# Reflectors multiplied up in the merges' root loops, and a last stage with x as the weight and its groups overlapped

## The diff under test

The reflectors' block factors no longer wait for the eigenvectors. Their Gram matrices, the squaring rounds, and the product of all four blocks into one 512x512 matrix are cut into small steps (`reflector_steps`) that TensorE and ScalarE take in the root loops of levels 1 to 4, after the third turn and ahead of `off`. In level 4's root loop this product is also multiplied onto the fourth turn's input `vt2`, and so the fourth turn yields U itself. The back-transformation after the last level is gone; 16 transposes give U's transpose.

In the last stage `x` is the weight of the first product, straight from `xs`, and its result is already the transposed form, so the copies and transposes of `x` go; W1 is applied after U with four wide matmuls in place of sixteen narrow ones. The next group's first product is put between the W1 and W2 products of the present one. The layer norm works on four batch elements of one row tile at a time, as each tile's last product ends, and the scaling and the store of a group follow during the next. Loops are unrolled.

```diff
+def reflector_steps():
+
+    low = range(NT - 1, 0, -1)
+    steps = {lv: [] for lv in range(len(LEVELS))}
+    steps[1] = [("gram", p) for p in range(NT)] + [("start", p) for p in range(NT)]
+    for r in range(6):
+        steps[2 if r < 3 else 3] += [("square", p) for p in range(NT)] + [("grow", p) for p in range(NT)]
+    steps[3] += [("across", p) for p in range(NT)] + [("block", p) for p in range(NT)]
+    for pb in low:
+        steps[4] += [("front", pb)] + [("apply", pb, t) for t in range(pb, NT)]
+    steps[4] += [("front", 0)] + [("finish", t) for t in range(NT)]
+    steps[4] += [("flip", t) for t in range(NT)] + [("merge", t) for t in range(NT)]
+    return steps
...
+        flatpair = pair[:].rearrange("p k s -> p (k s)")
+        mrows = (flatpair[:, 0:N], flatpair[:, N:2 * N], vyrow[:], scrow[:])
...
-            with sp.Fori(0, GROUPS) as i:
-                sp.wait_ge(b_done, i + 1)
+            for g in range(GROUPS):
                 for t in range(NT):
-                    sp.dma_start(out[bass.ds(4 * i, 4), t * P:(t + 1) * P, :].rearrange("b p d -> p b d"), xs[:, bass.ds(4 * i, 4), t, :]).then_inc(s_out, 16)
+                    sp.wait_ge(b_done, NT * g + t + 1)
+                    sp.dma_start(out[4 * g:4 * g + 4, t * P:(t + 1) * P, :].rearrange("b p d -> p b d"), xs[:, 4 * g:4 * g + 4, t, :]).then_inc(s_out, 16)
             sp.wait_ge(s_out, 16 * NT * GROUPS)
...
+            for p in range(NT):
+                pool.wait_ge(refl_sb, R_BASE[1] + p + 1)
+                pool.tensor_tensor(lap[:, p, P:2 * P], lap[:, p, 0:P], ltm[:, 0, 0:P], ALU.mult).then_inc(refl_low, 1)
...
+            def reflectors(lv):
+
+                for n, step in enumerate(REFLECTORS[lv]):
...
+                    act.wait_ge(refl_ps, R_BASE[lv] + n + 1)
+                    b = bank[4 + p]
+                    if what == "gram":
+                        m = act.activation(lap[:, p, 0:P], b[:, 0:P], ACT.Copy, scale=taus[:, 1, p:p + 1])
+                    if what == "start":
+                        act.activation(lap[:, p, 0:P], b[:, 0:P], ACT.Copy)
+                        m = act.activation(lap[:, p, 2 * P:3 * P], b[:, 2 * P:3 * P], ACT.Copy)
+                    if what == "square":
+                        m = act.activation(lap[:, p, 0:2 * P], b[:, 0:2 * P], ACT.Copy)
+                    if what == "grow":
+                        m = act.activation(lap[:, p, 2 * P:3 * P], b[:, 2 * P:3 * P], ACT.Copy)
+                    if what == "across":
+                        m = act.activation(mrows[p][:, p * P:], b[:, p * P:], ACT.Copy, scale=taus[:, 0, p:p + 1])
+                    if what == "block":
+                        m = act.activation(mrows[p][:, p * P:], b[:, p * P:], ACT.Copy, scale=-1.0)
+                    if what == "front":
+                        m = act.activation(junk[:, p * P:], bank[4][:, p * P:], ACT.Copy)
+                    if what == "apply":
+                        m = act.activation(vcols[:, step[2], p * P:], bank[4 + step[2]][:, p * P:], ACT.Copy)
+                    if what == "finish":
+                        m = act.activation(lap[:, p, :], b[:], ACT.Copy)
+                    if what == "flip":
+                        m = act.activation(vt[:, p, :], b[:], ACT.Copy)
+                    if what == "merge":
+                        m = act.activation(vt2[:, p, :], b[:], ACT.Copy)
+                    m.then_inc(refl_sb, 1)
...
                 copy_vt(lv, n, "turn2", vt)
                 copy_vt(lv, n, "turn3", vt2)
+                reflectors(lv)
...
 
-            act.wait_ge(u_ready, 1)
-
-            with act.Fori(0, GROUPS) as i:
+            for t in range(2):
+                act.wait_ge(un_ps, t + 1)
+                act.activation(vt2[:, t, :], bank[4 + t][:], ACT.Copy).then_inc(un_sb, 1)
+
+            def keep_q(g):
+
                 for j in range(NT):
-                    act.activation(ga[:, j, :], xs[:, bass.ds(4 * i + j, 1), :, :].rearrange("p b t d -> p (b t d)"), ACT.Copy).then_inc(m_in, 1)
+                    act.wait_ge(q_ps, 4 * g + j + 1)
+                    act.activation(ga[:, j, :], bank[j][:], ACT.Copy).then_inc(q_sb, 1)
+
+            keep_q(0)
+            for g in range(GROUPS):
                 for j in range(NT):
-                    act.wait_ge(m_xt, 4 * i + (j + 1))
-                    act.activation(gb[:, j, :], bank[j][:], ACT.Copy).then_inc(m_xts, 1)
-                for j in range(NT):
-                    act.wait_ge(m_h, 4 * i + (j + 1))
-                    act.activation(lap[:, j, :], bank[j][:], ACT.Relu, bias=b1col[:]).then_inc(m_hs, 1)
-                act.wait_ge(m_ys, 4 * i + 4)
-            act.wait_ge(var_ready, 2)
-            act.activation(stat[:, 1, :], stat[:, 0, :], ACT.Sqrt).then_inc(var_root, 1)
+                    act.wait_ge(m_h, 4 * g + j + 1)
+                    act.activation(lap[:, j, :], bank[4 + j][:], ACT.Relu, bias=b1col[:]).then_inc(m_hs, 1)
+                if g:
+                    act.wait_ge(var_ready, g + 1)
+                    act.activation(stat[:, 1, 16 * g - 16:16 * g], stat[:, 0, 16 * g - 16:16 * g], ACT.Sqrt).then_inc(var_root, 1)
+                if g + 1 < GROUPS:
+                    keep_q(g + 1)
+            act.wait_ge(var_ready, GROUPS + 1)
+            act.activation(stat[:, 1, 48:64], stat[:, 0, 48:64], ACT.Sqrt).then_inc(var_root, 1)
 
         @block.tensor
...
+
+            def reflectors(lv):
+
+                if REFLECTORS[lv]:
+                    pe.wait_ge(vt_copied, 4 * lv + 3)
+                for n, step in enumerate(REFLECTORS[lv]):
+                    what, p = step[0], step[1]
+                    b, seg, rest = bank[4 + p], slice(p * P, (p + 1) * P), slice((p + 1) * P, N)
+                    y, yt, grown = lap[:, p, 0:P], lap[:, p, P:2 * P], lap[:, p, 2 * P:3 * P]
+                    pe.wait_ge(refl_sb, R_BASE[lv] + copied_before(lv, n))
+                    if what == "gram":
+                        m = cell_of(b[:, 0:P], *[(vcols[:, t, seg], vcols[:, t, seg]) for t in range(p, NT)])
+                    if what == "start":
+                        pe.wait_ge(refl_low, p + 1)
+                        cell_of(b[:, 0:P], (yt, ident[:]))
+                        m = cell_of(b[:, 2 * P:3 * P], (yt, ident[:]), (ident[:], ident[:]))
+                    if what == "square":
+                        cell_of(b[:, 0:P], (yt, y))
+                        m = cell_of(b[:, P:2 * P], (y, yt))
+                    if what == "grow":
+                        m = cell_of(b[:, 2 * P:3 * P], (yt, grown), (ident[:], grown))
+                    if what == "across":
+                        for t in range(p, NT):
+                            m = pe.transpose(b[:, t * P:(t + 1) * P], vcols[:, t, seg], ident[:])
+                    if what == "block":
+                        m = cell_of(b[:, p * P:], (grown, mrows[p][:, p * P:]))
+                    if what == "front":
+                        m = cell_of(bank[4][:, seg], (vcols[:, p, seg], ident[:]))
+                        if p < NT - 1:
+                            m = cell_of(bank[4][:, rest], *[(vcols[:, t, seg], vcols[:, t, rest]) for t in range(p + 1, NT)])
+                    if what == "apply":
+                        t = step[2]
+                        b, rows_t = bank[4 + t], mrows[p][:, t * P:(t + 1) * P]
+                        m = cell_of(b[:, seg], *([(ident[:], ident[:])] if t == p else []), (rows_t, junk[:, seg]))
+                        if p < NT - 1:
+                            m = cell_of(b[:, rest], *([(ident[:], vcols[:, t, rest])] if t > p else []), (rows_t, junk[:, rest]))
+                    if what == "finish":
+                        for t in range(NT):
+                            old = [] if (p == 0) != (t == 0) else [(ident[:], ident[:])] if p == 0 else [(vcols[:, t, seg], ident[:])]
+                            m = cell_of(b[:, t * P:(t + 1) * P], *old, (junk[:, seg], mrows[0][:, t * P:(t + 1) * P]))
+                    if what == "flip":
+                        for u in range(NT):
+                            m = pe.transpose(b[:, u * P:(u + 1) * P], vt2[:, u, seg], ident[:])
+                    if what == "merge":
+                        m = cell_of(b[:], *[(vt[:, u, seg], lap[:, u, :]) for u in range(NT)])
+                    m.then_inc(refl_ps, 1)
+
...
                 pe.wait_ge(dc_ops, ASKS[lv, "turn2"])
                 turn(gb, vt2, 4 * lv + 1)
                 turn(ga, vt, 4 * lv + 2)
+                reflectors(lv)
                 spread(wide, bank[2], "off")
                 pe.wait_ge(dc_ops, ASKS[lv, "nrm"])
                 by = gb if n < P else mix
...
                         m = pe.matmul(bank[1][:, 36 + mt:37 + mt], dif[:, kt, (mt - g) * P:(mt - g + 1) * P], ones[:, 0:1],
                                       start=(kt == g), stop=(kt == g + wt - 1))
                 m.then_inc(dc_prods, 1)
+                if REFLECTORS[lv]:
```

(257 more changed lines are left out.)

4 lines of the change are left out of this document (removed).

## The computation

```python
def reference(x, adj, ...):
    # first layer: two adjacency products, four LSTM passes (not touched)
    x = layernorm(x + _L0_gnn_ref(x, adj, ...), axis=-1)
    x = layernorm(x + _L1_gnn_ref(x, adj, W1, b1, W2, b2), axis=-1)
    return x

def _L1_gnn_ref(features, A, W1, b1, W2, b2):
    deg = A.sum(0) + A.sum(1) - diagonal(A)
    d = where(deg > 0, rsqrt(deg), 0)
    L_norm = d[:, None] * (diag(deg) - A) * d[None, :]
    _, U = eigh(L_norm)                               # 512 x 512
    agg = einsum('mn,bnd->bmd', U.T, features)
    h = relu(agg @ W1 + b1)
    out = h @ W2 + b2
    return einsum('nm,bmd->bnd', U, out)
```

## Baseline

| | before |
|---|---|
| time, median of 3 (lowest to highest) | 5474.39 us (5474.37 to 5475.57) |
| profiled execution: its time, its span | 5473.27 us, 5471.5 us |
| TensorE matmul busy | 3346.4 us, 61% |
| TensorE weight load busy | 2350.3 us, 43% |
| VectorE busy | 4280.1 us, 78% |
| ScalarE busy | 974.1 us, 18% |
| GpSimd busy | 353.1 us, 6% |
| mean granted TensorE clock | 0.583 |
| chain that ended last | VectorE 61%, TensorE 31%, issue 7%, ScalarE 1% |

### One profiled run, no edit

The page is one execution under the profiler, slowest core; times in us unless marked ns, Lnnn a source line. Parts: engine busy times, 40 slices in busy tenths (PEclk is TensorE's granted clock), DMA queues, the critical chain, the costliest instruction groups (busy, mean ns, idle before and its releaser), DMA issues.

```text
span 5471.5 us, 76319 instructions
## 1 busy us (share of the span) xinstructions
PE 3346.4 (61%) x18912; PEld 2350.3 (43%) x18912; DVE 4280.1 (78%) x27125; ACT 974.1 (18%) x4360; POOL 353.1 (6%) x1802
## 2 busy tenths in 40 slices
PE   6888888788877777777766556575122130330675
PEld 4566656666666666666632222222122130210343
DVE  7666666777778888888889999999888879799334
ACT  1111112222222222222211243333000000000010
POOL 1111111111111111000000000000000000000000
PEclk6555555555555555555577778787555555565688
DMA  2000000000000000000000000000000000000001
GB/s 62 1 1 1 1 1 1 1 1 1 1 1 1 1 1 1 1 1 1 1 1 1 1 1 1 1 1 1 1 0 0 0 0 0 0 0 0 0 0 31
DMA packets 20803, 17.42 MB, mean 3 GB/s; under 512 B 6544, under 2 KB 16784, under 8 KB 20368
## 3 DMA queue, kind: packets, MB, share of 16 engines
q1 hardware_dynamic: 20368, 12.65, 0.9%
HBM read 8.41 MB, written 4.20 MB: 2 GB/s over the span
## 4 chain that ended last, share of the span: by engine, by line
DVE 61%; PE 31%; issue 7%; ACT 1%; DMA 0%; DVEq 0%
PE bank L490 10%; PE bank L502 5%; PE bank L494 3%; PE bank L473 2%; DVE qp L1309 2%; DVE ycol L946 2%; DVE dif L1693 2%; PE bank L485 2%; DVE ts L978 2%; DVE tau_row L962 1%; DVE qp L1296 1%; DVE jcol L970 1%; DVE gated L960 1%; DVE lapw L981 1%; DVE pcol L958 1%
## 5 line engine op out<-in xcount | busy, mean ns | idle before, releaser
L490 PE MATMUL bank<-lapw,hid 128*32 128x160 f32 (+3 forms) x10200 | 659.9, 421 | 59.9 <-DVE lapw L919 16.2
L561 PE MATMUL bank<-hid,rows 128*128 128x512 f32 (+1 forms) x504 | 323.1, 809 | 272.0 <-ACT dif L361 268.9
L490 PEld LDWEIGHTS bank<-lapw,hid 128*32 128x32 f32 x10200 | 394.1, 162 | 185.0 <-DVE lapw L981 83.0
L502 PE MATMUL bank<-xp,ones 128*128 128x1 f32 x1020 | 299.2, 362 | 278.8 <-DVE xp L970 278.8
L500 PE MATMUL bank<-xp,ones 128*128 128x1 f32 x1020 | 299.2, 362 | 186.0 <-DVE xp L952 186.0
L502 PEld LDWEIGHTS bank<-xp,ones 128*128 128x128 f32 x1020 | 255.7, 312 | 322.3 <-DVE xp L970 322.3
L500 PEld LDWEIGHTS bank<-xp,ones 128*128 128x128 f32 x1020 | 255.7, 311 | 229.6 <-DVE xp L952 229.6
L561 PEld LDWEIGHTS bank<-hid,rows 128*128 128x128 f32 x504 | 121.6, 248 | 464.9 <-ACT dif L361 293.5
L473 PE MATMUL bank<-xn,ones 128*128 128x2 f32 x1020 | 299.2, 363 | 18.5 <-DVE xn L899 17.4
L324 ACT ACTIVATE swap<-vcols 128x4 f32<-128x4 f32 (+3 forms) x510 | 105.5, 207 | 1149.1 <-DVE xp L952 1149.1
L494 PEld LDWEIGHTS bank<-lapw,ident 128*128 128x128 f32 x956 | 240.2, 312 | 157.9 <-issue 157.9
(11 more groups left out here) (753 smaller groups left out, 8090.1 us busy)
## 6 DMA issues: line engine op xcount, KB each, us to landing
out_x<-xs SPq DMA_DIRECT2D x16, 256.0 KB, 3.3
lapw<-in_adj SPq DMA_DIRECT2D x1, 1024.0 KB, 5.6
bias_rows<-in_L_gnn_bg SPq DMA_DIRECT2D x8, 64.0 KB, 6.0
hid<-pair SPq DMA_DIRECT2D x32, 1.0 KB, 1.7
bias_rows<-in_L_gnn_b SPq DMA_DIRECT2D x4, 64.0 KB, 5.9
wg<-in_L_gnn_Wg SPq DMA_DIRECT2D x2, 64.0 KB, 5.0
wg<-in_L_gnn_W SPq DMA_DIRECT2D x2, 64.0 KB, 4.6
dif<-in_L_gnn_Wih SPq DMA_DIRECT2D x1, 0.5 KB, 7.4
```

The source lines that it names most:

```text
L490: m = pe.matmul(bank[1][32 * q:32 * q + 32, 0:(T + 1) * 32].rearrange("p (u i) -> p u i", i=32), acols[:, t, k:k + 1].to_broadcast([P, 32] ...
L502: pe.matmul(bank[2][:, 4 * NB:4 * NB + 1], ones[:, 0:P], xp[:, 1:2], start=True, stop=True).then_inc(vp_ps, 1)
L561: m = pe.matmul(bank[4 * h + q][:, 0:cols_], wih_t[:, p - 1, q * P:(q + 1) * P], hid[:, b0:b0 + nb, t:t + (nw - 1) * p + 1:p], start=True, ...
```

## Timing with the edit

Change in run time: -4.0%.

The changed kernel took 5257.27 us (median of four runs, 5255.64 to 5260.22), against 5474.38 us for the kernel before in the same comparison. The ratio is 0.9604, 95% interval 0.9588 to 0.9621: 217 us less.

What follows compares the result with a forecast made beforehand. One serial chain bounds the end, with TensorE bounding the last stage: 5099 us plus 141, 5, about 12 and 7.3 gives a 5264 us span; extraction adds about 2, measurement 1.8: about 5269, forecast 5270, 8 in 10 between 5254 and 5300.

Steps and rivals of the forecast that it cites:

- 140 us as what the chain loses: Between the last level's transposes and the last stage: reflector work moves into root loops, taking 140 us off the serial chain.
- the moved work would fit: Level 4's root loop: some 150 products, 75 us, plus some 20 for copies and hand-offs, inside TensorE's 165.9 us wait.
- The rival, that the steps would outlast the loops: Root loops of every level: steps with ScalarE copies delay `off` by over 205 us, about 5490 us; slower given 0.02.
- The last stage bound by TensorE: Last stage: 35 us a group instead of about 50, 141 for four; VectorE's 22 a group hidden except last tile.
- products and hand-offs: Last stage, after the transposed U's copies: 141 us for four groups plus 5 us of hand-offs.
- last tile's norm, root and scaling: End of the last stage, after the last products: VectorE's unhidden work on the last tile, about 12 us.
- last store: Kernel's end: 7.3 us for the last store, taken from the kernel before as 5471.5 less 5464.2.
- the 2 us for extracting the factors: VectorE's extraction of the reflector factors: claimed to add about 2 us to the time.

## Afterwards

### Why the prediction was right

The forecast was 5270 us, between 5254 and 5300, and faster; the kernel took 5257.27 us, 217 us less than before.

**The main cause: about 143 us of reflector work left the chain that sets the end, because TensorE could do it while VectorE searched for roots.** With that half of the change alone the kernel took 5328.0 us instead of 5475.1, 147.1 us less. In its trace the last stage starts 143.4 us earlier (5099.16 instead of 5242.52 us), and the stage itself, left as it was, is 3 us shorter. Before, 145 us lay between the transposes of the eigenvectors and the last stage, in which TensorE was busy for 88.7 us and VectorE for 47.4, each waiting for the other. This is that stretch in the windows view of the kernel before (us; busy us and instructions of TensorE, its weight loads, VectorE, ScalarE and GpSimd; granted clock; DMA share; GB/s):

```profile
5097.00:5242.00 145.00, 88.74 (x246) 52.33 (x244) 47.39 (x188) 2.19 (x4) 0.00 (x0) 0.64 0.00 0
```

The prediction named 140 us as what the chain loses, and that held.

**That the moved work would fit was right, and its size was overestimated.** The step said about 95 us in level 4's root loop, 75 for the products and 20 for copies and hand-offs, against a wait of 165.9 us. The trace shows 40 us, 4855.3 to 4895.0, and TensorE then waits another 124.5 us for VectorE. Of the 40 us TensorE was busy for 34.0, where 75 were said, and idle for 6.0, where 20 were said. The estimate took 0.5 us for each small product from a row at half clock (0.50 in that stretch before). The moved work follows the third turn with a gap of 2.2 us, TensorE was granted 1.00 in the 10 us ahead of it, and with work of its own it was granted 0.96 of its 2.4 GHz. So a price read from an idle stretch at half clock was too high, by about a factor of two, for the work that filled it. The Trainium skill says in "TensorE: Matmul & The Clock Gate", section "What's actually happening", that throttled is the default state and that activity releases the throttle; this trace agrees, with 0.96 in those 40 us and 0.50 in the idle 110 us from 4900 on. Without any reflector step the kernel took 5256.3 us, 1.0 us less than with them and inside the runs' spread: the work is hidden, and not only shortened.

**The rival, that the steps would outlast the loops and hold `off` back, fell.** There are 124.5 us of margin in level 4, and leaving out the steps of all levels gained nothing that can be told from noise. The profiled execution of the changed kernel began its fourth turn 2.6 us later than the one before, but two other kernels with the same steps began it at 5076.1 and 5077.6 us, against 5077.4 before. So the steps don't bring this shift with them; no run shows what did.

**The last stage bound by TensorE was right: 71 us.** With the new stage alone the kernel took 5403.8 us instead of 5475.1. The step said 35 us a group and 141 for four, with VectorE's 22 us a group hidden but for the last tile; the trace shows 35.8 from group to group, in which VectorE is busy for 21.4, and 143.5 us from the first product (5101.1) to the end of the last (5230.65 + 14.00 = 5244.65). With the groups put one after the other the kernel took 25.3 us more, so the interleaving is about a third of this half. The other 46 us were not split by a run. The traces of the kernel before and of the one with its groups in turn split them so:

- About 15 lie at the end: before, 22.3 us passed from the root of all groups' variances (5449.2) to the end of the span, and in the changed kernel 7.5 us from the root of the last group's (5250.9).
- About 8 lie at the start: before, the transposes and the narrow W1 products of the first group stood ahead of its product with U (5242.5 to 5250.6).
- About 23 lie in the groups. Before, 15.6 us passed from a group's last product to the next group's first (5282.7 to 5298.3), and the norm of the whole group set them; with the groups in turn it was 6.0, since the norm of three row tiles runs beside the last products. The four wide W1 products, now in the chain, cost 3.4 us a group of it back.

In the later groups the transposes and copies of x had cost nothing: they ran beside the norm, and behind them TensorE still waited for VectorE, 6.4 us at the first boundary.

**Why it came out 13 us lower than forecast.** The terms that follow the transposed U, said and measured: products and hand-offs 146 and 143.5 us; last tile's norm, root and scaling 12 and 9.9 us (5244.65 to 5254.56); last store 7.3 and 3.8 us (5254.56 to 5258.4). That is 8 us of the 13. The rest is rounding up (the terms add up to 5268, not 5270), and that the profiled execution was the slowest of its four, 3 us above their median. That the start agreed (5101 said, 5101.1 measured) is luck: the 2 us for extracting the factors are not shown by any run (the instructions take about 1 us at 2777 us), and this execution began its fourth turn 2.6 us later than the one before, which others with the same steps did not.

The largest of these errors is the store: 7.3 us was read from the end of the kernel before, from its last link on the chain to the landing. But there the queue had been busy at 274 to 306 GB/s for nearly all of the 15 us in which 4.2 MB left, and some 1.7 MB were still to go when VectorE had done its last write: these 7.3 us were a backlog. In the changed kernel three groups leave earlier and only 1 MB remains for the end, of which some 0.8 MB is still to go at VectorE's last write (5254.56). So the 3.8 us are for the most part a backlog too, a smaller one: 0.8 MB at 280 to 294 GB/s takes about 2.8 us. The Trainium skill gives about 358 GB/s as one core's HBM limit in "DMA: Bandwidth & Descriptors", section "Specifications"; the store came to at most 306 GB/s here, and no run tried to raise it.

### What to carry to other kernels

When one engine runs a long iteration alone, look for work later in the program that doesn't depend on its result, and regroup the algebra (here the product of all reflectors, multiplied onto the last turn's input) until it can stand in that gap. Check the gap at its end: the wait that is left ahead of the next instruction that the loop releases, 124.5 us here, says whether the moved work is free. And before a time at the end of a kernel is carried into a sum, see whether it is one transfer's latency or a queue that is still emptying, and how much of the data will be left in the changed kernel.

### What was not expected of the hardware

Here a gap in TensorE's work cost more than itself. With the groups one after the other, the 16 products behind each of three gaps of 6.0 us took 16.62 us instead of 13.73 (14.00 behind a gap of 1 us), so about a third of the 8.5 us by which a group's period grew is clock: 0.93 granted in those stretches, 1.00 where the products were back to back. The same 16.7 us showed where the stage began behind the old reflector blocks, in which TensorE was busy for 88.7 of 145 us and was granted 0.64.
